# A graph layer's edge loop: twelve pairs' source rows selected by TensorE in place of six, and another order of TensorE's work in a turn

## The diff under test

Twelve pairs are selected by TensorE in place of six, two in each stretch of 30 turns. A half takes 7 or 8 turns of 6 or 7 blocks (18 or 21 matmuls) where it took 15 turns of 3 or 4 blocks (9 or 12). GpSimd gathers 181 pairs in place of 187. The three pairs fetched by SyncE stand at turns 64, 118 and 184; the early pairs stay where they were. In a turn TensorE now does both halves of the filters, then the job, the sums, the selection, and last the first layer of the pair two ahead. VectorE starts on a pair when its filters are done (`fil_done`) and no longer waits for the first layer of the pair two ahead (`after(s)` of `pe_turn`).

```diff
@@ -45,10 +45,10 @@
 assert len(GROUP_OF) == PAIRS and all(STEP * (n - 1) + WIN <= 512 for _, n in GROUPS)
 
 
-SEL_PAIRS = 6
+SEL_PAIRS = 12
 SEL_HALVES = 2 * SEL_PAIRS
 SEL_FROM = 10
-SEL_BLOCKS = ((4, 4, 4, 4) + (3,) * 11,) * 2
+SEL_BLOCKS = ((7, 6, 6, 6, 6, 6, 6, 6), (7, 7, 7, 7, 7, 7, 7))
 SEL_MOST = max(SEL_BLOCKS[0] + SEL_BLOCKS[1])
 SEL_STEP = sum(len(b) for b in SEL_BLOCKS)
 assert all(sum(b) == NODE_TILES for b in SEL_BLOCKS)
@@ -70,7 +70,7 @@
 assert max(SEL_TURNS) < PAIRS - 3
 
 
-ROW_TURNS = (70, 130, 196)
+ROW_TURNS = (64, 118, 184)
 ROW_TILES = (L, L, L)
 ROW_SLOTS = (None, 0, 1)
 ROW_OF = {s: m for m, s in enumerate(ROW_TURNS)}
@@ -84,7 +84,7 @@
 assert len(PIECES) + 2 < SEL_FROM
 
 
-EARLY_TURNS = tuple(SEL_FROM + 26 + SEL_STEP // 2 * r for r in range(EARLY_PAIRS))
+EARLY_TURNS = tuple(SEL_TURNS[r] + SEL_STEP // 2 + 3 for r in range(EARLY_PAIRS))
 MAIN_TURNS = [s for s in range(PAIRS) if s not in EARLY_TURNS + SEL_TURNS + ROW_TURNS]
 assert len(MAIN_TURNS) == PAIRS - len(EARLY_TURNS + SEL_TURNS + ROW_TURNS)
 MAIN_OF = {s: i for i, s in enumerate(MAIN_TURNS)}
@@ -356,8 +356,8 @@
         row_src_in, row_scaled = sem("row_src_in"), sem("row_scaled")
         row_in = [[sem(f"row_in{m}_{i}") for i in range(ROW_SIGNALS)] for m in range(ROW_PAIRS)]
         e_gathered = [sem(f"e_gathered{r}") for r in range(EARLY_PAIRS)]
-        pe_turn, hid_done, oh_done, msg_done, masked, first_done, red_done, half_msg, half_first, half_masked, half_red, win_done, group_done = (
-            sem(n) for n in ("pe_turn", "hid_done", "oh_done", "msg_done", "masked", "first_done", "red_done", "half_msg",
+        pe_turn, fil_done, hid_done, oh_done, msg_done, masked, first_done, red_done, half_msg, half_first, half_masked, half_red, win_done, group_done = (
+            sem(n) for n in ("pe_turn", "fil_done", "hid_done", "oh_done", "msg_done", "masked", "first_done", "red_done", "half_msg",
                              "half_first", "half_masked", "half_red", "win_done", "group_done"))
         n_relu, job_made, job_taken, n_rows, last_l1, last_mid, last_l2, last_row = (
             sem(n) for n in ("n_relu", "job_made", "job_taken", "n_rows", "last_l1", "last_mid", "last_l2", "last_row"))
@@ -944,7 +944,7 @@
 
             def pair(s):
                 one_hots(s)
-                dve.wait_ge(pe_turn, after(s))
+                dve.wait_ge(fil_done, s + 1)
                 if s in SEL_MARKS:
                     marks(SEL_MARKS[s])
                 if s + 1 in SEL_COUNT:
@@ -1213,18 +1213,17 @@
                     for a in range(FILL):
                         hidden(a)
                 i = filters(s, 0)
+                if tiles_in(s) == L:
+                    i = filters(s, 1)
+                i.then_inc(fil_done, 1)
                 if s in JOBS:
                     job(s)
-                if tiles_in(s) == L:
-                    i = filters(s, 1)
-                if s + FILL < PAIRS:
-                    hidden(s + FILL)
-                else:
-                    i.then_inc(pe_turn, 1)
                 for a in SUMS_AT.get(s, ()):
                     pair_sums(a)
                 if s in SEL_COUNT:
                     select(s)
+                if s + FILL < PAIRS:
+                    hidden(s + FILL)
 
             for s in range(PAIRS):
                 pair(s)
```

## What the kernel has to compute

```python
# x: 6250 x 128 nodes; src, dst: 206250 edges, sorted by dst; edge_attr: 206250 x 50
h = relu(layernorm(x))
W = silu(edge_attr @ fw1 + fb1) @ fw2 + fb2        # a filter for each edge
xn = silu(h @ aw1 + ab1) @ aw2 + ab2               # a row for each node
agg = segment_sum(W * xn[src], dst)
out = x + h + silu(agg @ ow1 + ob1) @ ow2 + ob2
```

## Baseline

| what | value |
|---|---|
| median of 3 runs | 2589.54 us (2583.72 to 2611.59) |
| the profiled execution | 2600.63 us, span 2598.8 us |
| mean granted TensorE clock | 0.76 of full speed |
| PE (TensorE's matmuls) busy | 1628.9 us (63%) |
| DVE (VectorE) busy | 1336.3 us (51%) |
| POOL (GpSimd) busy | 1459.1 us (56%) |
| ACT (ScalarE) busy | 346.2 us (13%) |
| chain that ended last | PE 38%, another core or an unknown queue 34%, issue 17%, DVE 7%, ACT 4% |

### Profiler output for the unedited kernel

The page is one execution under the profiler, slowest core; times in us unless marked ns, Lnnn a source line. Parts: engine busy times, 40 slices in busy tenths (PEclk is TensorE's granted clock), DMA queues, the critical chain, the costliest instruction groups (busy, mean ns, idle before and its releaser), DMA issues.

```text
span 2598.8 us, 26256 instructions
## 1 busy us (share of the span) xinstructions
PE 1628.9 (63%) x7573; PEld 1007.3 (39%) x7573; DVE 1336.3 (51%) x2155; ACT 346.2 (13%) x418; POOL 1459.1 (56%) x1547
## 2 busy tenths in 40 slices
PE   3455666566667667676766657657566656576665
PEld 2343333334334334343443434434343434343444
DVE  5375445346445445464464454455445545454455
ACT  3222111111111111010111011011110110010111
POOL 5466555555455554556555655644556546556563
PEclk9667777778778878877787777768677677677776
DMA  4432221222221222122222222212222222222221
GB/s 144 147 100 71 65 70 51 62 57 72 60 65 57 70 73 59 54 81 62 68 71 61 58 70 70 74 52 69 71 67 61 73 64 68 60 71 72 56 84 41
DMA packets 84372, 181.97 MB, mean 70 GB/s; under 512 B 30401, under 2 KB 43841, under 8 KB 84225
## 3 DMA queue, kind: packets, MB, share of 16 engines
q0 software_dynamic: 49280, 101.02, 14.7%
q10 hardware_dynamic: 22368, 66.07, 7.9%
q1 hardware_dynamic: 12576, 13.17, 1.5%
HBM read 170.51 MB, written 9.63 MB: 69 GB/s over the span
## 4 chain that ended last, share of the span: by engine, by line
PE 38%; another core or an unknown queue 34%; issue 17%; DVE 7%; ACT 4%; DMA 0%; ACTq 0%; SPq 0%; DVEq 0%
PE banks L1188 11%; PE banks L1145 10%; PE banks L1132 8%; PE banks L1197 3%; PE banks L1077 2%; DVE sums L877 2%; ACT hid L550 2%; DVE banks L874 1%; DVE banks L881 1%; PE banks L1084 1%; ACT hs L624 1%; DVE stats L848 0%; PE banks L1062 0%; PE banks L1068 0%
## 5 line engine op out<-in xcount | busy, mean ns | idle before, releaser
L485 POOL DMA_INDIRECT xg<-node_table,src x1492 | 1412.1, 946 | 1073.7 <-DVE banks L874 627.9
L1145 PE MATMUL banks<-wts,hid 128*128 128x128 f32 x3224 | 534.0, 305 | 238.4 <-issue 237.2
L909 DVE TENSOR_SCALAR spare<-sel_marks 128x512 bf16<-128x512 bf16 x588 | 144.2, 303 | 1008.6 <-remote 616.0
L1145 PEld LDWEIGHTS banks<-wts,hid 128*128 128x128 f32 x3224 | 509.4, 219 | 307.0 <-issue 273.1
L1132 PE MATMUL banks<-attr,wts 50*128 50x512 f32 x806 | 303.4, 812 | 410.0 <-issue 93.8
L1188 PE MATMUL banks<-spare,parts 128*128 128x512 bf16 x1764 | 510.3, 437 | 74.6 <-issue 72.7
L877 DVE TENSOR_REDUCE sums<-banks 128x128 f32<-128x1024 f32 (+1 forms) x408 | 494.0, 1211 | 13.6
L550 ACT ACTIVATE hid<-banks,cols 128x1024 f32<-128x1024 f32 x202 | 224.6, 1112 | 1493.2 <-remote 1067.3
L1188 PEld LDWEIGHTS banks<-spare,parts 128*128 128x128 bf16 x1764 | 196.6, 114 | 327.2 <-issue 209.2
L874 DVE TENSOR_TENSOR banks<-banks,xg 128x1024 f32<-128x1024 f32 (+1 forms) x189 | 228.2, 1207 | 79.5 <-remote 58.8
L1132 PEld LDWEIGHTS banks<-attr,wts 50*128 50x128 f32 x806 | 80.7, 233 | 453.8 <-issue 404.4
(11 more groups left out here) (111 smaller groups left out, 454.7 us busy)
## 6 DMA issues: line engine op xcount, KB each, us to landing
attr<-in_attr ACTq DMA_DIRECT2D x67, 768.0 KB
e_x<-node_table SPq DMA_DIRECT2D x2048, 0.5 KB
xg<-node_table,src POOLq DMA_INDIRECT x1492
row_first<-node_table SPq DMA_DIRECT2D x1024, 0.5 KB
hs<-node_table ACTq DMA_DIRECT2D x6, 512.0 KB
sel_src<-in_sel_src ACTq DMA_DIRECT2D x12, 256.0 KB
resid_s<-residual ACTq DMA_DIRECT2D x8, 256.0 KB
out<-res ACTq DMA_DIRECT2D x8, 256.0 KB
```

The source lines that it names most:

```text
L485: pool.indirect_dma_start(xg[:, i % XG, j, :], None, table[:, :], bass.IndirectOffsetOnAxis(ap=src[:, s * L + j:s * L + j + 1], axis=0))\
L909: last = dve.tensor_scalar(sel_hot[:, s % 2, i, :], sel_marks[:, k % 2, :], float(k // 2 + 1), None, ALU.is_equal)
L1145: i = pe.matmul(to[:, j * P:(j + 1) * P], hid[:, s % 2, at], w["fw2_s"][:, :], start=False, stop=j == TPG - 1)
```

## On the chip

Slower: a run takes 1.5% more time than it did.

The kernel takes 2638.79 us (median of 10 runs, 2623.1 to 2663.49) against 2601.68 us for the kernel before in the same number of runs (2583.72 to 2612.36): a ratio of 1.0152, 95% interval 1.0108 to 1.0197. It is 1.5% slower, where 2490 us were forecast. The profiled execution has a span of 2618.7 us.

The account below looks back on a forecast made before the run. The prediction took GpSimd's gathers to set the pace: 2590 us, minus 75 for six pairs fewer, plus 100 for the added selection, minus 125 for the new order, gives 2490 us, with a range of 2340 to 2680 us.

Parts of the forecast that it names:

- GpSimd's gathers set the pace, six fewer save 75 us: GpSimd's gathers: at 12.4 us a pair they bound the kernel, so six pairs fewer take off 75 us.
- The cycle of 24.9 us for two pairs: GpSimd's rhythm: eight gathers in 10 us, two pairs back to back, then 5.2 us waiting until VectorE has read a buffer.
- A fifth of the selection's 510 us on the path, 100 us: TensorE's doubled selection: 510 us more busy time, mostly hidden in each cycle's quiet part, 100 us added before the next filters.
- The new order closes 1.5 us of GpSimd's gap in each cycle, 125 us: TensorE's turn order: VectorE freed from the first layer and a job, GpSimd's gap 1.5 us shorter in some 85 cycles, 125 us.
- The way to the other side that was named: TensorE's 12 us stall persists each cycle, work no longer fits: cycles about 29 us, near 2750 us; slower by over 1%: 0.23.

## Review

### Why the prediction was wrong

The main cause: six pairs fewer for GpSimd are worth their gather time only where GpSimd sets the pace, and in this kernel it doesn't. In most cycles of two gathered pairs TensorE has a slow phase: for some 11 us it starts one instruction in 0.7 to 2.1 us, waiting for nothing that the profile shows. These phases, 468 us of them before and 493 us after, set the pace together with TensorE's work between them, and the added selection lengthened that work. It is shown by a pair of runs with the slow phases gone: with GpSimd waiting for each pair to land before it issues the next, twelve selected pairs took 0.891 and six took 0.918 of the kernel before, so the same step gains 69 us; without that wait, in the same order of the turn, it goes from 0.981 to 1.015 and loses some 90 us.

- "GpSimd's gathers set the pace, six fewer save 75 us" was the step that failed. The cycle of 24.9 us for two pairs was read rightly in one place (over the whole kernel GpSimd took 13.3 us a pair, not 12.4), but 5.2 us of it was GpSimd waiting for TensorE's slow phase to end, and taking a pair away doesn't take away a turn of TensorE and VectorE. The profile before had a sign of it: the chain that ended last held no share of GpSimd. With the selection's matmuls and comparisons held at about the level of six pairs, six gathered pairs fewer brought 0.9808 to 0.9772, 9 us (19 us by the medians), and the intervals of the two runs overlap.
- "A fifth of the selection's 510 us on the path, 100 us" had about the right size: halving the matmuls of the twelve pairs took the kernel from 1.0152 to 0.9811, 89 us, or 66 us by the medians. That was luck, as the fifth was a guess and its reason, that most of the selection fits into the quiet part of a cycle, didn't hold: an undisturbed turn grew from about 5.8 to 7.7 us, and with a slow phase in most cycles there was no room for all of it. The busy time itself rose by only 383 us, as the mean granted clock went from 0.760 to 0.833.
- "The new order closes 1.5 us of GpSimd's gap in each cycle, 125 us" had the right sign and was too large: the order alone gave 0.9808, 50 us, and with twelve pairs it was worth 2 to 3%, 50 to 85 us. GpSimd's wait for VectorE stayed (618.5 us with the order alone, 627.9 before). What VectorE waited for was not the place of the first layer in the turn but TensorE's slow phase, which holds the filters just as well: after the change the filters' last matmuls are shown done at 1439.88 us, and VectorE, which now waits for them alone, began at 1455.33 us, at the end of a slow phase.
- The steps as measured are -50 us for the order, -9 for six gathered pairs fewer, +10 for the comparisons and +89 for the matmuls, +40 us together. As each is the difference between two kernels that follow one another on the way from the kernel before to the change, the sum must come out at the measured 1.52% and is no check of its own. By the medians the four are -48, -19, +39 and +66 us.
- The way to the other side that was named, slow phases that go on whatever TensorE has to do, is the one that came, at a quarter of its price: 2750 us were named for it, 160 us above the kernel before, and 40 came. Its own terms, 12 us of slow phase and 2.2 turns of 8.7 us, add up to 31 us and not to the 29 us of its cycle; the cycles looked at took 25.5 and 27.6 us, with turns of 7.7 us. With the old order the twelve pairs took 1.035 to 1.048 of the kernel before; the new order's relief was not in that estimate.

What share of the time each slow phase costs is not shown. Their total doesn't order the kernels: with the order alone they filled 578 us and the kernel was faster than before, with the twelve pairs alone 380 us and it was slower.

The Trainium skill, Perfetto Trace Analysis, section Tensor Engine Instruction (MATMUL, LD_WEIGHTS), says that a matmul's reported end is estimated from its size and not observed. The trace before agrees. Its timeline has the first layer's matmuls done at 1463.26 us, and VectorE, which waited for them, began 11.6 us later:

```profile
1462.13 1.13 PE L1132 MATMUL banks<-attr,wts 50*128 50x512 f32 x4
...
1474.84 0.69 DVE L909 TENSOR_SCALAR spare<-sel_marks 128x512 bf16<-128x512 bf16 x3 [12.41 <-remote]
```

A matmul that looks finished in front of a slow phase need not be, or its signal comes late; the trace doesn't tell these apart.

### What to carry to other kernels

Before work is taken from an engine that seems to set the pace, ask what ends its own waits: here GpSimd stood 5 us in each cycle for something that its own gathers had brought about two engines away. When an engine makes slow progress without a wait, look at what another engine does over the same stretch, and break that rhythm first; the small wait that cost GpSimd 2.4 us a pair took 12% off the changed kernel, and made six selected pairs more worth what they were meant to be worth. Two changes put in together had opposite signs, -1.9% for the new order and +3.5% for the pairs on top of it, and only runs of each part show it.

### What the runs showed of the hardware

Indirect DMAs issued by GpSimd back to back slow other engines. In the kernel before, 1 of 36 runs of eight gathers and 41 of 71 runs of 16 or 24 had a slow phase of over 4 us in or behind them; in the kernel after, 2 of 63 runs of up to eight and 44 of 56 longer ones. In the records most phases begin 10 to 18 us after the first gather of a run, when the ninth or a later one is issued, and most end about 3 us after the last. TensorE then starts an instruction each 0.7 to 2.1 us. Behind the phase looked at (1437.8 to 1450.0 us, kernel before) it had the lower clock for a turn: 0.53 of full speed and 8.5 us, against 1.00 and 5.8 us for the next. SyncE, which issues single rows by its own queue, slows down with it, as the kernel before shows in its DMA issues of 1425 to 1437 us and of 1437 to 1450 us:

```profile
e_x<-node_table SPq DMA_DIRECT2D x20, 0.5 KB
```

```profile
e_x<-node_table SPq DMA_DIRECT2D x12, 0.5 KB
```

It doesn't take SyncE's rows to bring it about: in the kernel before SyncE issued its last row at 2317 us, and TensorE has another slow phase from 2523.8 to 2538.9 us, in a run of 24 gathers. The transfers aren't late either; the gathers land about 2.3 us after their issue in a slow phase as outside of one, and the DMA engines' mean busy share is 0.23. With a wait for the landing after each eight, 4 us of such phases are left with twelve selected pairs and none with six.

Which part of the chip is shared there stays open; whether it is the number of gathers issued or the pause between eights that matters was not tried. The Trainium skill, Advanced Engine Details and Errata, section Engine Queue Depths, gives GpSimd's queue as 8 deep on this chip; that the phases begin past the eighth gather in the records fits it, and no run here shows that it is the reason. The fit is loose, as a phase may begin earlier than it is seen: in the kernel after the filters' matmuls shown done at 1439.88 us, whose end VectorE saw only at 1455.33, stand 7.4 us behind the first gather of their run (1432.52), and the ninth was issued at about 1442.6 us.
